# A macaron block on one core: the broadcast of the experts' biases behind the first five row blocks, the second weights' high parts on GpSimd, and a table load and a fold moved within the routing stage

## The chip, the core and the metric

The kernel runs on one core of a Trainium2 chip. The metric is the device time of one execution in microseconds; the time before is the median of three runs. The engines are called TensorE (PE in the rows, with its weight loads as PEld), VectorE (DVE), ScalarE (ACT), GpSimd (POOL) and SyncE (SP, which only issues transfers).

## The reference, cut to what matters

A token mixer stands between two passes of the same feed-forward network of experts: 4096 tokens of 256 channels, 15 experts of which each token takes three, and one shared expert for all.

```python
def _L0_ffn_ref(x, ...):                       # E, TOPK = 15, 3;  F = 256;  FS = 512
    scores = softmax(xt @ gate_w.T)
    topk_w, topk_idx = top_k(scores, TOPK)     # weights of a token normed to sum 1
    h = einsum('td,efd->etf', xt, fc1_w) + fc1_b
    xh, g = h[..., :F], h[..., F:]
    a = gelu(g) * xh * geglu_mult
    y = einsum('etd,te->td', einsum('etf,edf->etd', a, fc2_w) + fc2_b, comb)
    ys = (gelu(gs) * xs * s_geglu_mult) @ s_fc2_w.T + s_fc2_b      # the shared expert
    return y + ys
x = x + 0.5 * ffn(layernorm(x))
x = x + attn(layernorm(x))
x = x + 0.5 * ffn(layernorm(x))
```

## The kernel before, in words

There are five stages, one after the other: routing and experts of the first feed-forward pass (tag `m1`), the mixer, and routing and experts of the second (tag `m2`, the same code). Between stages all engines meet at a barrier. Each engine runs its own list of instructions in order, with waits on semaphores between them; the order within an engine is written out by hand.

**Routing** (`route`, line 153). The tokens come in eight chunks of 512. For each chunk the statistics (VectorE, `stats`), the square root (ScalarE, `deviation`, line 624), the normalization (two of four tiles on ScalarE, `norm`, line 628, two on GpSimd, line 340), the transposes (TensorE, `turn_x`), the copy back (ScalarE, `turned`), the scores, their transpose (`scored`, `keep_logits`, lines 640 and 645) and the search for the three best experts (VectorE, `find`, line 421) follow each other, with the chunks staggered: ScalarE's loop at line 706 has twelve steps, and step `c` handles the logits of chunk `c - 4`, the root of `c`, the normalization of `c - 1`, the copy of `c - 2` and the scores of `c - 3`. In step 6 ScalarE also runs `fold_high` (line 651): four activations that multiply the shared expert's second weights by their scale, and one that rounds them to the matrix unit's shorter format. In step 7 it loads the table for Exp (line 712), which `soft_part(0)` needs in step 9.

Then the shared expert runs chunk by chunk. TensorE multiplies four column blocks `f` per chunk (`fc1`), ScalarE takes the GELU (line 687), VectorE the product; after block 1 of the next chunk TensorE does the second product (`fc2`). Every float32 product is made of three products of rounded high parts and low rests; the high parts are copies into the rounded format on ScalarE, the low ones subtractions on VectorE. `fold_low` (VectorE, line 532) and `fc2(0)` wait for the fold, and so does SP before it loads the experts' second weights over the shared ones (line 297). When all chunks are searched, VectorE computes positions (`count`, `place`), and GpSimd scatters the tokens' rows, 96 indirect transfers, to a buffer in memory sorted by expert (line 374), beside the shared expert's products. The shared expert's results leave through ScalarE's queue (`store`, line 668); the semaphore `s_out` counts them and is waited for only in the next stage.

**Experts** (`experts`, line 837). 110 blocks of 128 rows in eleven turns of ten; the first turn is written apart. SP loads the rows of block `b` into one of R = 5 buffers (line 890), from block 5 on when the buffer is free, and behind block 0 the biases of all 15 experts' second products, spread to 128 partitions (`b2`, line 892). ScalarE copies the expert's first weights (`copy_w`, line 919), the row's share and the transposed block (`copy_x`, line 928), and takes the GELU (`gelu`); TensorE transposes (`turn_x`, line 1041), multiplies (`fc1`, line 1049) and, two blocks later, multiplies by the second weights (`fc2_whole` in the first turn, line 1061; `fc2` with split parts in the others, line 1071). VectorE makes the row indices for the scatter (`meta`, line 976), which from block 5 on wait for the scatter of the block five before, then the products (line 985), the rests of the second weights (`w2_low`, line 1000) and the scaled result (`scale`, line 1007, whose first call waits for `b2`). In the first turn ScalarE also rounds the second weights of all experts, two experts behind each GELU (`w2_high`, line 950). GpSimd scatters each block's result with addition (line 903); its first scatter waits for `s_out`, since the stores fill the rows it adds to, and each scatter waits for the one two before it. TensorE leaves the first turn when all high and low parts are there (line 1095).

```python
for q in range(U):                              # ScalarE, the first turn
    copy_w(*at(h, q, 1), expert(act, words, q + 1))
    copy_x(*at(h, q, 1))
    gelu(h, q)
    for e in range(2 * q, min(2 * q + 2, E)):
        w2_high(e)
```

Of the kernel before, what the change touches and what calls it, by code (L numbers as in the profile page):

```python
# [86 lines left out]
def macaron_kernel(nc, x, mu_x, W_x1, W_x2, x_biasT, W_r, W_w1, W_w2, b_w2, W_k, W_v, W_g, u, gn_w, gn_b,  # L87
# [4 lines left out]
    with ctx:  # L92
# [60 lines left out]
        def route(tag, x_src, w1, w2, sums):  # L153
# [17 lines left out]
            with ExitStack() as sc:  # L171
# [451 lines left out]
                def _(act):  # L623
# [59 lines left out]
                    def turn(c):  # L683
                        for f in range(KFS):
                            act.wait_ge(s_h, c * KFS + f + 1)
                            after(act, s_a, c * KFS + f - 1)
                            act.activation(ge[:, f % 2, :], ph[f % 2][:, 1, :], ACT.Gelu,  # L687
                                           bias=bs1[:, KFS + f:KFS + f + 1]).then_inc(s_ge, 1)
                            if f == 1 and c + 1 < NC:
                                x_high(c + 1)  # L690
                            if f:
                                a_high(c, f - 1)
                            elif c:
                                a_high(c - 1, KFS - 1)
                            if f == 2 and c:
                                halve(c - 1)
                        if c:
                            store(c - 1)
                        if c == 0:
                            act.preload_act_table(ACT.Exp)  # L700
                            soft_part(1)
                            act.preload_act_table(ACT.Gelu)
# [3 lines left out]
                    for c in range(NC + 4):  # L706
# [4 lines left out]
                        if c == NC - 1:  # L711
                            act.preload_act_table(ACT.Exp)
# [11 lines left out]
                        if c == 6:  # L724
                            fold_high()
# [111 lines left out]
        def experts(tag, w1, w2, sums, s_out):  # L837
# [7 lines left out]
            with ExitStack() as sc:  # L845
# [39 lines left out]
                def _(sp):  # L885
                    for b in range(NB):
# [4 lines left out]
                        if b == 0:  # L891
                            sp.dma_start(b2[:, :], bcast(fc2_b.rearrange("e d -> (e d)"), 0, P)).then_inc(s_b2, 16)  # L892

                @block.gpsimd
                def _(pool):
                    for b in range(NB):
                        pool.wait_ge(s_meta, b + 1)
                        pool.wait_ge(s_ysb, b + 1)
                        if b == 0:
                            pool.wait_ge(s_out, 16 * NC)  # L900
# [17 lines left out]
                def _(act):  # L918
# [31 lines left out]
                    def w2_high(e):  # L950
                        act.activation(w2_of(w2s[0], e), w2_of(w2, e), ACT.Copy).then_inc(s_whi, 1)  # L951

                    def turn(h, first, last):
# [4 lines left out]
                        for q in range(U):  # L958
# [8 lines left out]
                            if first:  # L967
                                for e in range(2 * q, min(2 * q + 2, E)):
                                    w2_high(e)
# [1045 lines left out]
```

## Time and profile before

| | us |
|---|---|
| runs, median of three | 1518.14 |
| lowest and highest | 1517.38, 1519.72 |
| the profiled execution | 1517.09 |
| its span | 1515.4 |
| first routing stage | 0 to 195.7 |
| first expert stage | 195.7 to 519.6 |
| mixer | 519.6 to 980.3 |
| second routing stage | 980.3 to 1168.3 |
| second expert stage | 1168.3 to 1515.4 |

The profile is of one execution. The span runs from the first to the last instruction; 1.7 us lie around it. Busy shares over the whole span are TensorE 89%, VectorE 68%, ScalarE 60%, GpSimd 60%; they mix stages with different limits. A timeline row gives start, duration, engine, line, operation, output and inputs, the count of merged instructions, and in brackets how long the engine sat idle before it and what ended the wait. SPq and ACTq are the engines' queues of transfers.

### The profile page before, as it was taken

What the parts mean: (1) busy time and instruction counts of PE and PEld (TensorE: products, weight loads), DVE (VectorE), ACT (ScalarE), POOL (GpSimd) and SP (SyncE); (2) the same over time, 40 slices, a digit from 0 to 9 for tenths busy, and PEclk for the clock granted to TensorE, in tenths of its full rate; (3) what the DMA queues carried; (4) which work ended last, traced back from release to release, by engine and by line L of the source; (5) the groups of instructions that cost most, each with busy time, mean ns of one, the idle gap of its engine ahead of it and who ended that gap; (6) DMA issues with size and microseconds to landing.
All of it is one profiled execution on the core that took longest, in us unless ns stands there. A gap on an engine that the chain in (4) does not pass through costs nothing. (4 is left out here: it accounts for less than half of the span.)

```text
span 1515.4 us, 32174 instructions
## 1 busy us (share of the span) xinstructions
PE 1351.3 (89%) x9164; PEld 1099.1 (73%) x9165; DVE 1024.7 (68%) x2548; ACT 906.0 (60%) x2004; POOL 906.9 (60%) x744
## 2 busy tenths in 40 slices
PE   4999969999999588899999998559998899999991
PEld 3788869999999444444455554447887899999991
DVE  7766337666666438798899989376753666666661
ACT  6443358888888344455555545174333788888880
POOL 3477725555555435697788877325775355555552
PEclk9999989999999788999999999879999999999995
DMA  9455745666666521001211100235467456666556
GB/s 288 164 185 201 291 134 95 104 99 100 99 99 99 113 81 56 1 28 57 70 56 46 39 28 29 71 125 205 150 224 249 86 97 100 99 99 99 95 89 121
DMA packets 143881, 169.36 MB, mean 112 GB/s; under 512 B 21831, under 2 KB 128334, under 8 KB 142702
## 3 DMA queue, kind: packets, MB, share of 16 engines
q0 software_dynamic: 41808, 61.42, 23.1%
q1 hardware_dynamic: 93534, 98.44, 20.9%
q10 hardware_dynamic: 8448, 8.39, 1.6%
q8 instruction: 45, 0.74, 0.2%
q14 instruction: 46, 0.38, 0.1%
HBM read 92.28 MB, written 85.06 MB: 117 GB/s over the span
## 5 line engine op out<-in xcount | busy, mean ns | idle before, releaser
L1056 PE MATMUL m_eph<-m_exT,m_ew1s 128*128 128x128 f32 x3520 | 433.1, 277 | 1.8 <-ACT m_ew1s L922 1.3
L1056 PEld LDWEIGHTS m_eph<-m_exT,m_ew1s 128*128 128x128 f32 x3520 | 413.8, 193 | 3.8 <-issue 1.8
L374 POOL DMA_INDIRECT xg_scratch<-m_xg,m_pos x192 | 206.1, 1073 | 96.0 <-issue 76.7
L903 POOL DMA_INDIRECT sum_scratch<-m_ey,m_esidx x110 | 173.5, 1578 | 149.6 <-DVE m_esidx L981 97.4
L922 ACT ACTIVATE m_ew1s<-m_w 128x1028 f32 x220 | 233.2, 1060 | 19.3 <-issue 19.3
L989 DVE SCALAR_TENSOR_TENSOR m_eaT<-m_eph,m_ew1s,m_eaT 128x128 f32<-128x128 f32 x440 | 133.9, 346 | 132.1 <-ACT m_eaT L940 132.0
L1077 PE MATMUL m_epy<-m_ew2s,m_eaTs 128*128 x1224 | 195.2, 295 | 2.5 <-DVE m_ey L1013 2.5
L940 ACT ACTIVATE m_eaT<-m_eph,m_ew1s 128x128 f32<-128x128 f32 x440 | 137.3, 364 | 94.8 <-PE m_eph L1056 67.8
L1326 POOL TENSOR_TENSOR t_P<-t_S,t_rT 128x512 f32<-128x512 f32 x128 | 161.5, 1279 | 45.5 <-DVE t_S L1435 41.0
L777 PE MATMUL m_ph<-m_xTs,m_ws1s 128*128 128x512 f32 x768 | 179.1, 391 | 0.8 <-DVE m_aT L565 0.8
L1435 DVE TENSOR_TENSOR_SCAN t_S<-t_dec,t_S,t_psV 128x512 f32<-128x512 f32 x128 | 163.9, 1280 | 6.7
L777 PEld LDWEIGHTS m_ph<-m_xTs,m_ws1s 128*128 128x128 f32 x768 | 142.6, 188 | 30.7 <-DVE m_aT L565 1.7
L1077 PEld LDWEIGHTS m_epy<-m_ew2s,m_eaTs 128*128 128x128 f32 x1224 | 158.3, 190 | 2.9 <-issue 2.9
L903 POOL DMA_INDIRECT out_x<-m_ey,m_esidx x55 | 86.6, 1574 | 95.9 <-DVE m_esidx L981 60.0
L1303 POOL TENSOR_TENSOR t_xi<-t_tm,t_yT 128x512 f32<-128x512 f32 x80 | 86.2, 1091 | 60.5 <-DVE t_tm L1422 32.5
L903 POOL DMA_INDIRECT x_scratch<-m_ey,m_esidx x55 | 87.2, 1586 | 55.6 <-DVE m_esidx L981 34.5
L1838 PEld LDWEIGHTS t_psV<-ident,t_rep 128*128 128x128 f32 x512 | 58.7, 145 | 84.9 <-issue 67.0
L1013 DVE TENSOR_TENSOR m_ey<-m_epy,m_eb 128x256 f32<-128x256 f32 x220 | 91.4, 416 | 22.6 <-ACT m_eshare L925 18.1
L1838 PE MATMUL t_psV<-ident,t_rep 128*128 128x128 f32 x512 | 83.5, 288 | 22.5 <-DVE t_S L1435 13.5
L777 PE MATMUL m_py<-m_ws2s,m_aTs 128*128 128x256 f32 x768 | 101.1, 288 | 0.0
L1046 PE MATMUL m_epT<-ident,m_exg 128*128 128x128 f32 x440 | 85.5, 276 | 13.7 <-DMA m_exg<-xg_scratch 11.6
L687 ACT ACTIVATE m_ge<-m_ph,m_bs 128x512 f32<-128x512 f32 x64 | 44.0, 688 | 88.6 <-PE m_ph L777 88.6
(226 smaller groups left out, 2254.3 us busy)
## 6 DMA issues: line engine op xcount, KB each, us to landing
m_exg<-xg_scratch SPq DMA_DIRECT2D x220, 136.0 KB, 2.3
m_w<-in_fc_wT SPq DMA_DIRECT2D x30, 512.0 KB
t_part<-sum_scratch SPq DMA_DIRECT2D x16, 512.0 KB, 5.6
m_w<-in_fc_wT SPq DMA_DIRECT2D x30, 256.0 KB, 6.7
m_xg<-in_x SPq DMA_DIRECT2D x8, 512.0 KB, 7.4
sum_scratch<-m_xr ACTq DMA_DIRECT2D x8, 512.0 KB, 3.9
x_scratch<-t_x SPq DMA_DIRECT2D x8, 512.0 KB, 3.0
t_xr<-x_scratch SPq DMA_DIRECT2D x8, 512.0 KB, 4.0
```

Of the source, the lines that this page charges most:

```text
L374: pool.indirect_dma_start(out=xg_dram[:, :], out_offset=bass.IndirectOffsetOnAxis(ap=idx, axis=0), in_=rows, in_offset=None).then_inc(s_sc ...
L777: last = pe.matmul(dst, left(i, n), right(j, n), start=start and t == 0, stop=t == len(terms) - 1)
L903: pool.indirect_dma_start(out=sums[b % 2][:, :], out_offset=bass.IndirectOffsetOnAxis(ap=sidx[b % R][:, 0:1], axis=0), in_=y[b % R][:, :], ...
L922: act.activation(w1s[q % R][:, :], w1[:, bass.ds(e * W1, W1)], ACT.Copy).then_inc(s_w1, 1)
L940: last = act.activation(aT[q % 2][:, f, :], ph[q % 2][:, KF + f, :], ACT.Gelu, bias=w1s[q % R][:, b1 + KF + f:b1 + KF + f + 1])
L989: last = dve.scalar_tensor_tensor(aT[q % 2][:, f, :], ph[q % 2][:, f, :], w1s[q % R][:, b1 + f:b1 + f + 1], aT[q % 2][:, f, :], ALU.add, A ...
L1013: dve.tensor_tensor(y[q % R][:, :], py[q % 2][:, :], b2[:, bass.ds(e * D, D)], ALU.add).then_inc(s_yb, 1)
L1056: last = pe.matmul(ph[q % 2][:, f, :], w1s[q % R][:, k * 2 * F + f * P:k * 2 * F + (f + 1) * P], xT[q % 2][:, k, :], start=k == 0, stop=k ...
L1077: last = pe.matmul(py[q % 2][:, :], aTs[q % 2][:, i, k, :], w2s[j][:, bass.ds(e * (KF * D) + k * D, D)], start=t == 0, stop=t == len(terms ...
L1326: pool.tensor_tensor(Pr[v % 8][:, :], St[:, v, 0:C], rT[n % 2][:, :], ALU.mult).then_inc(S["P"], 1)
L1435: dve.tensor_tensor_scan(St[:, v, 1:C + 1], dec[n % 2][:, :], psV[v % 2][:, :], St[:, v, 0:1], ALU.mult, ALU.add).then_inc(S["S"], 1)
L1838: last = pe.transpose(psV[v % 2][:, i * P:(i + 1) * P], rep[v % 4][:, i, :], ident[:, :])
```

## The change

The diff has four parts, all in code that runs once in each feed-forward pass. `fold_high` moves from ScalarE's step 6 to behind the first GELU of the shared expert's first chunk. The Exp table load moves from step 7 to the end of step 8. `b2` is loaded behind row block 4 instead of behind block 0. The rounded copies of the experts' second weights are made by GpSimd, 15 copies ahead of all its scatters and behind its wait for `s_out`, in place of ScalarE.

```diff
--- before.py
+++ after.py
@@ -686,6 +686,8 @@
                             after(act, s_a, c * KFS + f - 1)
                             act.activation(ge[:, f % 2, :], ph[f % 2][:, 1, :], ACT.Gelu,
                                            bias=bs1[:, KFS + f:KFS + f + 1]).then_inc(s_ge, 1)
+                            if c == 0 and f == 0:
+                                fold_high()
                             if f == 1 and c + 1 < NC:
                                 x_high(c + 1)
                             if f:
@@ -708,8 +710,6 @@
                             keep_logits(c - 4)
                         if c < NC:
                             deviation(c)
-                        if c == NC - 1:
-                            act.preload_act_table(ACT.Exp)
                         if 1 <= c <= NC:
                             norm(c - 1)
                         if 2 <= c < NC + 2:
@@ -721,8 +721,8 @@
                             act.activation(ws1s[:, 0, :, :], ws1[:, :, :], ACT.Copy).then_inc(s_whi, 1)
                         if c == 5:
                             x_high(0)
-                        if c == 6:
-                            fold_high()
+                        if c == NC:
+                            act.preload_act_table(ACT.Exp)
                         if c == NC + 1:
                             soft_part(0)
                     act.preload_act_table(ACT.Gelu)
@@ -888,16 +888,17 @@
                         after(sp, s_meta, b - R + 1)
                         after(sp, s_share, b - R + 1)
                         sp.dma_start(xg[b % R][:, :], xg_dram[b * P:(b + 1) * P, :]).then_inc(s_in[b % R], 16)
-                        if b == 0:
+                        if b == R - 1:
                             sp.dma_start(b2[:, :], bcast(fc2_b.rearrange("e d -> (e d)"), 0, P)).then_inc(s_b2, 16)
 
                 @block.gpsimd
                 def _(pool):
+                    pool.wait_ge(s_out, 16 * NC)
+                    for e in range(E):
+                        pool.tensor_copy(w2_of(w2s[0], e), w2_of(w2, e)).then_inc(s_whi, 1)
                     for b in range(NB):
                         pool.wait_ge(s_meta, b + 1)
                         pool.wait_ge(s_ysb, b + 1)
-                        if b == 0:
-                            pool.wait_ge(s_out, 16 * NC)
                         after(pool, s_add[b % 2], 16 * (b // 2))
                         whole = sums[b % 2].shape[0] > T
                         pool.indirect_dma_start(
@@ -947,9 +948,6 @@
                         after(act, s_y, b - 1)
                         act.activation(aTs[q % 2][:, 0, :, :], aT[q % 2][:, :, :], ACT.Copy).then_inc(s_ahi, 1)
 
-                    def w2_high(e):
-                        act.activation(w2_of(w2s[0], e), w2_of(w2, e), ACT.Copy).then_inc(s_whi, 1)
-
                     def turn(h, first, last):
                         words = [word_of(act, h, 0)]
                         if first:
@@ -964,9 +962,6 @@
                             if not first or q >= U - 1:
                                 a_high(*at(h, q, -1))
                             gelu(h, q)
-                            if first:
-                                for e in range(2 * q, min(2 * q + 2, E)):
-                                    w2_high(e)
                         if last:
                             a_high(h, U - 1)
                     turns(act, turn)
```

## Rows read from the trace of the kernel before

**Rows 1.** The chain of waits that ended last, in order of time: start, duration in us, what.

```profile
1169.36 7.28 DMA m_exg<-xg_scratch
```

**Rows 2.** Busy table by stretch: us, busy us (x) of PE, PEld, DVE, ACT, POOL; PEclk; DMA share; GB/s.

```profile
198.20:204.13 5.93, 0.75 (x4) 0.35 (x2) 0.00 (x0) 1.33 (x2) 0.00 (x0) 0.50 0.96 373
...
1171.45:1176.69 5.24, 0.00 (x1) 0.00 (x1) 0.00 (x0) 1.33 (x2) 0.00 (x0) 0.78 0.94 373
...
1180.80:1183.87 3.07, 2.50 (x20) 2.26 (x19) 0.74 (x3) 3.04 (x8) 0.00 (x0) 0.93 0.15 40
1183.87:1204.92 21.05, 20.77 (x153) 19.10 (x154) 17.34 (x46) 19.81 (x48) 9.33 (x6) 1.00 0.39 67
```

**Rows 3.** Timeline, first expert stage: start us, us, engine line op out<-in xcount [idle before <-releaser].

```profile
196.10 0.43 SPq L892 DMA_DIRECT2D m_eb<-in_fc_b  x1
...
198.99 0.38 ACT L931 ACTIVATE m_exT<-m_epT 128x256 f32<-128x256 f32 x1 [0.84 <-PE m_epT L1046]
...
204.41 3.54 PEld L1056 LDWEIGHTS m_eph<-m_exT,m_ew1s 128*128 128x128 f32 x16
```

**Rows 4.** DMA issues by line, 195.7 to 205 and 1164 to 1178: KB, us to landing.

```profile
m_eb<-in_fc_b SPq DMA_DIRECT2D x1, 1920.0 KB, 7.6
...
out_x<-m_xr ACTq DMA_DIRECT2D x1, 512.0 KB, 3.4
```

**Rows 5.** Timeline, second expert stage, the first weight loads.

```profile
1176.96 3.54 PEld L1056 LDWEIGHTS m_eph<-m_exT,m_ew1s 128*128 128x128 f32 x16
```

**Rows 6.** Timeline, first turn of the second expert stage: TensorE's weight loads and ScalarE.

```profile
1196.00 1.86 PEld L1056 LDWEIGHTS m_eph<-m_exT,m_ew1s 128*128 128x128 f32 x16 [0.29 <-issue]
...
1196.34 1.15 ACT L951 ACTIVATE m_ew2s<-m_w 128x512 fp32r<-128x512 f32 x2
...
1198.87 1.86 PEld L1056 LDWEIGHTS m_eph<-m_exT,m_ew1s 128*128 128x128 f32 x16
```

**Rows 7.** Timeline of ScalarE in the first routing stage.

```profile
29.94 1.71 ACT L654 ACTIVATE m_w<-m_w,m_gms 128x256 f32<-128x256 f32 x4
31.67 1.06 ACT L656 ACTIVATE m_ws2s<-m_w 128x1024 fp32r<-128x1024 f32 x1
...
33.81 0.30 ACT L626 ACTIVATE m_sd<-m_mv,eps 128x4 f32<-128x4 f32 x1 [0.98 <-DVE m_mv L409]
34.13 1.28 ACT L712 ACT_TABLE_LOAD   x1
...
43.35 0.22 ACT L647 ACTIVATE m_w<-m_py 128x60 f32<-128x60 f32 x1 [1.09 <-PE m_py L759]
...
52.69 0.69 ACT L687 ACTIVATE m_ge<-m_ph,m_bs 128x512 f32<-128x512 f32 x1 [2.69 <-PE m_ph L777]
```

**Rows 8.** Timeline, how each routing stage ends: last scatter, last store.

```profile
192.73 0.96 POOL L374 DMA_INDIRECT xg_scratch<-m_xg,m_pos  x1 [0.30 <-issue]
...
1167.40 0.38 ACTq L670 DMA_DIRECT2D out_x<-m_xr  x1
```

**Rows 9.** Groups of GpSimd by line and form: xcount | busy us, mean ns | idle before.

```profile
L1326 POOL TENSOR_TENSOR t_P<-t_S,t_rT 128x512 f32<-128x512 f32 x128 | 161.5, 1279 | 45.5 <-DVE t_S L1435 41.0 <-PE t_psO L1848 4.3
...
L344 POOL TENSOR_SCALAR m_xg<-m_xg,m_rs,m_nb 128x256 f32<-128x256 f32 x32 | 17.7, 562 | 48.0 <-DVE m_nb L418 47.9
...
L1267 POOL MEMSET t_headsum<- 128x240 f32 x1 | 0.3, 303 | 2.8 <-POOLq L845 2.8
```

**Rows 10.** Timeline: GpSimd at the end of the first expert stage, VectorE around block 5.

```profile
510.52 1.55 POOL L903 DMA_INDIRECT sum_scratch<-m_ey,m_esidx  x1 [0.94 <-DVE m_ey L1016]
...
515.28 1.55 POOL L903 DMA_INDIRECT sum_scratch<-m_ey,m_esidx  x1 [1.28 <-DMA sum_scratch<-m_ey,m_esidx]
...
1196.06 0.21 DVE L981 SCALAR_TENSOR_TENSOR m_esidx<-m_exg,filled,spare_row 128x1 int32<-128x1 int32 x1
...
1196.48 0.61 DVE L989 SCALAR_TENSOR_TENSOR m_eaT<-m_eph,m_ew1s,m_eaT 128x128 f32<-128x128 f32 x2 [0.21 <-ACT m_eaT L940]
```

**Rows 11.** One line, L1435: durations in ns min/median/max, first and last start.

```profile
L1435 DVE TENSOR_TENSOR_SCAN t_S<-t_dec,t_S,t_psV x128: 1278/1280/1284, 569.6 to 952.5; 128x512 f32<-128x512 f32 x128
```

## The prediction, made before the changed kernel was run

> **What bounds the kernel now.** I read the chain of waits first, because it says which stretch sets the end. It runs through the second expert stage from its first microseconds, and its first long piece is no computation but a load, 7.28 us of waiting for rows of `m_exg` [rows 1]. So the start of an expert stage lies on the path, and there are two such stages, separated by barriers; what each saves at its start comes off the end. The busy table shows that start: in the first stage TensorE works 0.75 us of 5.93 and in the second nothing of 5.24, while the DMA engines are 96% and 94% busy [rows 2]. The timeline names the load. SP issues row block 0, then the broadcast of `b2`, then row blocks 1 and on. `b2` is 1,920 KB and takes 7.6 us to land [rows 3, 4]; block 1 stands behind it in SP's queue. ScalarE has block 0 transposed and copied at 198.99 + 0.38 = 199.37, but the first `fc1` loads weights only at 204.41 [rows 3]; in the second stage TensorE has transposed block 0 by 1171.45 and the first `fc1` loads at 1176.96 [rows 2, 5]. After that the first ten blocks are shared by TensorE and ScalarE: one block has a TensorE gap of 0.29 us in front of its `fc1`, the next has none and follows after 1198.87 - 1196.00 = 2.87 us [rows 6]; seven blocks take 21.05 us, not 7 x 2.87 = 20.1 [rows 2]. ScalarE's two copies of `w2` cost it 1.15 us in each of these blocks [rows 6].
>
> The routing stages end differently. The first ends with GpSimd's last scatter at 192.73, whose chain begins with the first positions; the second ends with TensorE's last products and the store issued at 1167.40 [rows 8].
>
> **The change, part by part.** *Table load and fold in routing (twice).* The Exp table load of 1.28 us stands in front of normalization 6, which could otherwise start at 34.13 [rows 7]; behind it come TensorE's transposes, the logits and VectorE's search, and so the positions. At its new place it stands in front of the copy at 43.35, which has waited 1.09 us for TensorE [rows 7]. So 1.28 goes and 1.28 - 1.09 = 0.19 comes: 1.1 us. The fold's five activations, 1.71 + 1.06 us with one overlap, free nothing where they were: ScalarE waits there until 33.81 for VectorE's statistics anyway. Where they go, ScalarE waits 2.69 us for TensorE's second `fc1` [rows 7]; the fold needs about 2.7, so it fits with nothing left, and what would be late by tenths is GELU 1, which VectorE takes up only behind the positions. VectorE's low half and SP's weight loads, which wait for the fold, come after. In the second routing stage I take the same 1.1. Sum: **2.2 us**.
>
> *`b2` behind block R - 1 (twice).* Blocks 1 to 4 move ahead of it, 136 KB each; at the 373 GB/s of [rows 2] that is 0.4 us a block. Block 1 then lands before block 0 has been copied, and the first `fc1` can follow that copy by 0.1 us: 199.45 for 204.41. In the second stage 1171.45 + 0.38 for the copy [rows 3] + 0.1 is 1171.95 for 1176.96. That is 5.0 us each, **10.0**. Who is late next? `b2` itself: in the second stage store, five blocks and `b2` are some 3.2 MB, at 373 GB/s 8.6 us from the stage's start near 1168.8, so it lands near 1177.4; VectorE needs it for block 0's bias, not before the third `fc1` has ended, 1176.4 (below) + 1.86 = 1178.3. In the first stage the margin is larger. SP's load of block 5, behind `b2`, is wanted one block later still. Cost nil.
>
> *The clock.* The first `fc1` ran at the low level (1.2 GHz) in both stages, 3.54 us for 16 weight loads, where the same 16 take 1.86 at the high level [rows 3, 5, 6]. In the second stage the granted clock still averages 0.78 over the gap [rows 2]: it was high when TensorE stopped and fell in the gap that now goes. I count 3.54 - 1.86 = 1.7 us there. In the first stage the clock is 0.50 before and during the gap; between nothing and 1.7 I take half, 0.8. **2.5 us.**
>
> *Second weights on GpSimd.* ScalarE loses 30 copies. The third `fc1` came 3.07 us after the second, because two copies stood ahead of its own weights on ScalarE; TensorE's loads fill 2.26 of that [rows 2], so 0.8 goes. The seven blocks behind go from 21.05 to 20.1, 0.95 more. Twice 1.75: **3.5 us**.
>
> GpSimd's copy is not in the trace. Bounds for one 128x512: below, a fill without input, 0.303 for 128x240 or 0.65 in proportion, and as part of it is fixed I go down to 0.5; above, the two-input product of that shape, 1.279 [rows 9]. Nearest is the one-input `tensor_scalar`, 0.562 for half the columns [rows 9]: I take **1.0**, just under twice that, for the fixed part. The GPSIMD Engine Reference of the Trainium skill, section 3.1, holds a body of at most two operations bound by its port at 1.03 cycles an element, an estimate of 0.44 us plus dispatch; by it the stall below would be nil.
>
> The added wait: GpSimd first waits for the last store, and 15 copies and all scatters queue behind it. In the first stage the store has landed before the stage begins at 195.7, in the second it lands 3.4 us after 1167.40 [rows 4, 8], near 1170.8. The copies then end at 210.7 and 1185.8, and VectorE, which takes them in order, is never the earlier: it wants the first pair only behind the second `fc1`, and a pair for each block of 2.87. But the first row's scatter, ready some microseconds before that, waits too. VectorE's index for block 5 needs that scatter landed (buffers are five deep); from its start a scatter takes until it lets the next but one go, 515.28 - 510.52 = 4.8 us [rows 10]. So the index may run at 1185.8 + 4.8 = 1190.6. The third `fc1`, at 1183.87, moves by 5.0 + 1.7 + 0.8 to 1176.4, block 5's to 1176.4 + 3 x 2.87 = 1185.0. The index came 3.2 us behind that `fc1`, now 1188.2; its product ends 1.0 later, and that is 1.8 before TensorE needs it [rows 6, 10]. Stall 1190.6 - (1188.2 + 1.8) = **0.6 us** in the second stage. In the first, where the copies start with the stage, the same sum leaves 2.9 us over: nil. At 1.28 a copy the stalls are 4.8 and 1.3; below 0.96 none.
>
> **Sum:** 2.2 + 10.0 + 2.5 + 3.5 - 0.6 = 17.6 us. The profiled execution took 1517.09 (span 1515.4), 1.05 under the median of the runs, 1518.14; I take the gain off the median: **1500.5 us**.
>
> **Rivals.** *VectorE and GpSimd hold each other up.* The low half of `w2` on VectorE reads two operands from SBUF while GpSimd copies. Row against: VectorE's scans run 1278 to 1284 ns each, 128 of them, whether or not GpSimd multiplies beside them; row for: GpSimd's own products are 1279 on average beside them [rows 9, 11]. VectorE is busy 17.34 of 21.05 us in these blocks [rows 2], 0.4 a block under the new 2.87. If every low half waited for a whole copy, two a block, that is 1.6 us in three blocks of the second stage and two of the first: at most 8 us, 1508.5; with half a copy, 3 us, 1503.5. The Trainium skill says this of the chip outright (SBUF — State Buffer, Summary: rules for kernel authors): when a VectorE instruction with two SBUF inputs meets a GpSimd one that reads SBUF, the later fully blocks. The scans' constancy does not bear that out.
>
> *The copies are slow, and the kernel is slower.* The place is VectorE's index for block 5, behind the first scatter. With a copy of p us the stalls are 15p - 14.4 and 15p - 17.9; they eat the 18.2 us of gain at p = 1.68. At 2.0 they are 27.7 together: 1527.6. For it: nothing in the trace shows GpSimd writing this rounded type. Against: even two inputs cost 1.279 for this shape.
>
> *The load order changes nothing.* If `b2` and the blocks shared the engines from the start, block 1 would land no sooner: 10.0 and 2.5 fall away, 1513.0. Against: block 1, issued right behind `b2`, landed only when `b2` had.
>
> **How the numbers follow.** Forecast 0.73, port 0.15, slow copies 0.08, load order 0.04. Range: without stall and with the full clock gain in the first stage 18.2 + 0.9, or 1499.0, with 0.8 for the spread of runs **1498**; above, copies at 1.28 and no clock gain in the first stage cost 5.5 + 0.8, 1506.8, and the port rival reaches 1508.5: **1509**. About 0.2% of this kernel, 3.0 us, is what a measurement tells from no change. Faster takes in forecast, port and load order, 0.92; slow copies are 0.02 within 0.2% (p from 1.58 to 1.78) and 0.06 slower.
>
> **What would show it.** Right: `b2` issued after five row blocks; no gap of 5 us in front of the second transpose; the first `fc1` of the second stage in 1.9 us; 15 GpSimd copies near 1.0 us, from the stage's start in the first stage and some 2.5 us later in the second; blocks at 2.87 us. Wrong: a VectorE gap in front of index 5 above 3 us; low halves above 1 us; VectorE waiting for `b2` at its first bias add; the second routing stage not shorter by 1 us.

## The result, and the profile after

The changed kernel took 1497.30 us in the median of 4 runs (1490.28 to 1499.80), the kernel before 1518.93 beside it: a ratio of 0.9863, 95% interval 0.9819 to 0.9907. The forecast was 1500.5, a ratio of 0.988 to the median shown. Two later sets of runs of the same two kernels gave 0.9874 (0.9846 to 0.9902) and 0.9905 (0.9870 to 0.9940). So the kernel is faster by about 1 to 1.4%; the forecast was 1.2%.

The profiled execution after took 1490.28 us, the fastest of its four, and it must not be laid beside the 1517.09 of before without a look at the stages, since their 27 us include something that the change did not do. Each stage is cut at the same instruction in both traces (the first row load of an expert stage, the mixer's memset of [rows 9], GpSimd's first instruction of the second routing stage; the end of the span is read to 0.1 us):

| us | routing 1 | experts 1 | mixer | routing 2 | experts 2 |
|---|---|---|---|---|---|
| before | 195.70 | 323.90 | 460.67 | 187.99 | 347.14 |
| after | 194.03 | 315.04 | 453.39 | 187.06 | 339.08 |
| difference | -1.67 | -8.86 | -7.28 | -0.93 | -8.06 |

The mixer, in which the change touches nothing, gave 7.28 us of it. The busy table of before and after, from the mixer's 70th to its 120th microsecond, shows what differs (columns: us, busy us of PE, PEld, DVE, ACT and POOL with their counts, PEclk, DMA share, GB/s):

```profile
589.60:639.60 50.00, 44.17 (x179) 20.75 (x178) 43.62 (x55) 25.18 (x44) 35.14 (x29) 0.90 0.13 43
```

```profile
579.07:629.07 50.00, 44.82 (x202) 22.46 (x202) 45.35 (x59) 27.98 (x49) 40.03 (x34) 1.00 0.14 43
```

At a granted clock of 0.90 TensorE did 179 matmuls there, at 1.00 it did 202. Whether the change brings that is a question for the runs below; first the rows that answer to the forecast. The timeline of the changed kernel at the start of the first expert stage, to set beside [rows 3]:

```profile
194.03 2.25 SPq L890 DMA_DIRECT2D m_exg<-xg_scratch  x5
194.03 2.42 PEld L1096 LDWEIGHTS m_epy<-ident 128*128 128x128 f32 x12 [6.03 <-issue]
194.05 8.44 POOL L898 CAST m_ew2s<-m_w 128x512 fp32r<-128x512 f32 x15 [2.01 <-POOLq L171]
...
196.32 1.24 SPq L892 DMA_DIRECT2D m_eb<-in_fc_b  x1
...
197.82 1.86 PEld L1051 LDWEIGHTS m_eph<-m_exT,m_ew1s 128*128 128x128 f32 x16 [0.46 <-issue]
...
199.82 1.86 PEld L1051 LDWEIGHTS m_eph<-m_exT,m_ew1s 128*128 128x128 f32 x16
...
201.92 1.86 PEld L1051 LDWEIGHTS m_eph<-m_exT,m_ew1s 128*128 128x128 f32 x16
...
207.70 1.93 POOL L904 DMA_INDIRECT sum_scratch<-m_ey,m_esidx  x1 [5.22 <-DVE m_ey L1011]
```

Five row blocks go out in 2.25 us, the broadcast of the biases behind them, and the first `fc1` loads its weights 3.79 us into the stage, in 1.86 us; before it was 204.41 - 195.70 = 8.71 us into it, in 3.54. GpSimd's 15 copies start with the stage and take 8.44 us, 0.56 each, and the first scatter comes only after GpSimd has been idle for 5.22 us: it waits for its row, not for the copies. The second expert stage:

```profile
1149.52 2.56 SPq L890 DMA_DIRECT2D m_exg<-xg_scratch  x5
...
1151.94 9.34 POOL L898 CAST m_ew2s<-m_w 128x512 fp32r<-128x512 f32 x15 [6.82 <-DMA out_x<-m_xr]
1152.12 0.43 SPq L892 DMA_DIRECT2D m_eb<-in_fc_b  x1
...
1153.52 1.86 PEld L1051 LDWEIGHTS m_eph<-m_exT,m_ew1s 128*128 128x128 f32 x16 [0.33 <-issue]
...
1159.01 1.80 DVE L999 TENSOR_TENSOR m_ew2s<-m_w,m_ew2s 128x512 fp32r<-128x512 f32 x2
...
1160.73 0.56 DVE L976 SCALAR_TENSOR_TENSOR m_esidx<-m_exg,filled,spare_row 128x1 int32<-128x1 int32 x1
...
1162.27 0.42 DVE L1008 TENSOR_TENSOR m_ey<-m_epy,m_eb 128x256 f32<-128x256 f32 x1 [0.35 <-DMA m_eb<-in_fc_b]
...
1162.99 1.29 DVE L999 TENSOR_TENSOR m_ew2s<-m_w,m_ew2s 128x512 fp32r<-128x512 f32 x2
...
1164.01 1.77 POOL L904 DMA_INDIRECT out_x<-m_ey,m_esidx  x1 [2.72 <-DVE m_ey L1011]
```

Here the copies wait for the last store and begin 2.42 us into the stage (the forecast had 2.5), take 0.62 each on average, and again end 2.7 us before the first row is ready. The biases come 0.35 us late for VectorE's first use of them, and nothing waits for that. The pair of low halves at 1159.01, beside the copies, takes 1.80 us; the next, after them, 1.29.

The blocks that stood at 21.05 us in [rows 2], as the busy table of after:

```profile
1157.62:1177.71 20.09, 20.09 (x155) 19.02 (x154) 17.91 (x46) 13.58 (x35) 12.80 (x10) 1.00 0.53 119
```

Seven blocks in 20.09 us, 2.87 each; ScalarE is busy 13.58 us where it was 19.81, and TensorE shows no idle time in them. In the first routing stage, against [rows 7], ScalarE's timeline reads:

```profile
40.24 1.28 ACT L725 ACT_TABLE_LOAD   x1
41.70 0.22 ACT L647 ACTIVATE m_w<-m_py 128x60 f32<-128x60 f32 x1 [0.17 <-PE m_py L759]
...
48.25 1.70 ACT L654 ACTIVATE m_w<-m_w,m_gms 128x256 f32<-128x256 f32 x4
49.98 1.06 ACT L656 ACTIVATE m_ws2s<-m_w 128x1024 fp32r<-128x1024 f32 x1
51.04 0.69 ACT L687 ACTIVATE m_ge<-m_ph,m_bs 128x512 f32<-128x512 f32 x1
```

The table fills the wait in front of the copy of the logits, which has 0.17 us left of 1.09, and the fold fills the one in front of the next GELU: that GELU follows it without a gap.

### The profile page after: what moved, and what is told of

Its sections match the earlier page's. It is cut to its first block and busy times, and to the rows that moved or that the text cites. A ratio compares the mean times of both kernels' runs of the same rounds, so it can differ in the third digit from the quotient of the medians.

```text
span 1488.6 us, 32174 instructions
## 1 busy us (share of the span) xinstructions
PE 1340.0 (90%) x9164; PEld 1093.4 (73%) x9165; DVE 1024.4 (69%) x2548; ACT 891.9 (60%) x1974; POOL 922.6 (62%) x774
## 5 line engine op out<-in xcount | busy, mean ns | idle before, releaser
L923 ACT ACTIVATE m_ew1s<-m_w 128x1028 f32 x220 | 233.2, 1060 | 19.3 <-issue 19.3
L1008 DVE TENSOR_TENSOR m_ey<-m_epy,m_eb 128x256 f32<-128x256 f32 x220 | 91.7, 417 | 23.0 <-ACT m_eshare L926 18.1
L1833 PE MATMUL t_psV<-ident,t_rep 128*128 128x128 f32 x512 | 83.2, 287 | 21.4 <-DVE t_S L1430 12.4
L777 PEld LDWEIGHTS m_py<-m_ws2s,m_aTs 128*128 128x128 f32 x768 | 96.0, 191 | 0.0
L992 DVE TENSOR_TENSOR m_eaTs<-m_eaT,m_eaTs 128x256 fp32r<-128x256 f32 x204 | 86.2, 423 | 13.6 <-ACT m_eaTs L949 10.6
```

The lines of the kernel that those rows point to most:

```text
L777: last = pe.matmul(dst, left(i, n), right(j, n), start=start and t == 0, stop=t == len(terms) - 1)
L923: act.activation(w1s[q % R][:, :], w1[:, bass.ds(e * W1, W1)], ACT.Copy).then_inc(s_w1, 1)
L1008: dve.tensor_tensor(y[q % R][:, :], py[q % 2][:, :], b2[:, bass.ds(e * D, D)], ALU.add).then_inc(s_yb, 1)
L1833: last = pe.transpose(psV[v % 2][:, i * P:(i + 1) * P], rep[v % 4][:, i, :], ident[:, :])
```

## The experiments

All runs of the kernel before that stood beside these lie between 1508.3 and 1524.6 us, those of the changed kernel between 1488.8 and 1504.9: for either kernel one execution differs from another by up to 1%. The median of the kernel before was itself 1518.93, 1513.10, 1516.25 and 1516.65 in the four sets. Single parts are therefore read from stage lengths, each of one execution per single edit. These are all the profiled executions, in us; a star marks the stages in which an edit of that run acts:

| | routing 1 | experts 1 | mixer | routing 2 | experts 2 |
|---|---|---|---|---|---|
| before | 195.70 | 323.90 | 460.67 | 187.99 | 347.14 |
| before again | 195.84 | 324.06 | 461.12 | 187.92 | 347.46 |
| after | 194.03* | 315.04* | 453.39 | 187.06* | 339.08* |
| after, second | 193.09* | 314.96* | 460.93 | 190.15* | 340.17* |
| after, third | 195.91* | 315.40* | 461.65 | 187.28* | 340.66* |
| bias load alone | 197.29 | 318.08* | 461.70 | 188.28 | 340.25* |
| copies alone | 195.35 | 321.65* | 461.69 | 188.28 | 345.73* |
| table alone | 194.90* | 324.32 | 460.71 | 187.09* | 347.08 |
| fold alone | 195.46* | 323.97 | 456.06 | 188.34* | 347.47 |
| table and fold | 194.51* | 323.58 | 453.17 | 186.88* | 347.46 |
| all but the copies | 193.46* | 316.90* | 461.74 | 187.03* | 341.07* |
| after, copies twice | 195.02* | 321.90* | 455.81 | 189.36* | 347.61* |
| after, copies three times | 195.30* | 331.62* | 456.39 | 187.57* | 358.22* |
| biases in GpSimd's queue | 195.08 | 323.19* | 460.69 | 188.14 | 347.50* |

**The bias load alone.**

```diff
-                        if b == 0:
+                        if b == R - 1:
                             sp.dma_start(b2[:, :], bcast(...)).then_inc(s_b2, 16)
```

> The kernel before with one edit: the load of the second biases is issued behind the last of the five row loads. Stage lengths are taken between the same instructions as for the two kernels; before had 323.90 us in the first expert stage, 347.14 in the second, 460.65 in the mixer, 195.70 and 188.01 in the routing stages. The theory (the rows wait 5.0 us for the load, and the stage's first matmuls then run at the low clock) expects each expert stage shorter by 5.0 for the load and by about 1.7 for the clock: about 317.2 and 340.4, nothing in the routing stages, so about 1505.5 us. The rival that the load is hidden anyway expects 323.9 and 347.1. The rival that the clock gives nothing back expects 5.0 a stage, 1508.5 us. On the mixer: if the 7.28 us that it lost in the changed kernel, which does not touch it, are an effect of the shorter stage ahead of it, it is near 453 us here too; if they differ from run to run, it may be anywhere from 453 to 461.

Measured: expert stages of 318.08 and 340.25 us, 5.89 and 7.21 less than the medians of the five executions with the old expert stages (323.97 and 347.46). That is 13.1 us, the largest part of the whole gain, and the rival that it was hidden falls. The whole time fell less: 1506.45 us in the median of 7 against 1513.10, a ratio of 0.9952 (0.9932 to 0.9972), or 4 to 10 us. In the profiled execution the first routing stage and the mixer, in which nothing was edited, took 1.6 and 1.0 us more than in that of before; whether this is the rest of the difference in the other runs is not shown. The start of the first expert stage in the timeline:

```profile
201.08 2.70 PEld L1056 LDWEIGHTS m_eph<-m_exT,m_ew1s 128*128 128x128 f32 x16 [0.46 <-issue]
...
203.92 1.86 PEld L1056 LDWEIGHTS m_eph<-m_exT,m_ew1s 128*128 128x128 f32 x16
...
207.06 1.86 PEld L1056 LDWEIGHTS m_eph<-m_exT,m_ew1s 128*128 128x128 f32 x16 [1.10 <-ACT m_ew1s L922]
...
213.13 1.86 PEld L1056 LDWEIGHTS m_eph<-m_exT,m_ew1s 128*128 128x128 f32 x16 [0.30 <-issue]
...
228.12 1.86 PEld L1056 LDWEIGHTS m_eph<-m_exT,m_ew1s 128*128 128x128 f32 x16
```

The first `fc1` takes 2.70 us here, between the two prices: half the clock's gain, just what the forecast took. The rows also show what the copies cost once the load is out of the way: 1.10 us in front of the third `fc1`, for which TensorE waits on ScalarE, then 0.3 in front of every second one. From the second to the third it is 3.14 us, in the changed kernel 201.92 - 199.82 = 2.10; the seven blocks behind take 21.06, in the changed kernel 20.09. Together 2.0 us a stage.

**The copies alone, and all but the copies.** The first moves only `w2_high` from ScalarE to GpSimd; the second is the changed kernel with that part undone:

```diff
                 def _(pool):
-                    pool.wait_ge(s_out, 16 * NC)
-                    for e in range(E):
-                        pool.tensor_copy(w2_of(w2s[0], e), w2_of(w2, e)).then_inc(s_whi, 1)
                     for b in range(NB):
...
```

> The kernel before with one edit: GpSimd instead of ScalarE copies the high parts of the second weights; the load of the biases stays behind the first row load. The theory expects 0.9 to 1.75 us less in each expert stage, so a time lower by 1.8 to 3.5 us, seven blocks of the first turn at 2.87 us instead of 3.01, and no wait for the first scatter, since the copies (0.56 to 0.62 us each) end before the first row is ready to scatter. The rival that the GpSimd copies hold VectorE up expects stages that are no shorter, or longer by up to 4 us, with VectorE's operations in the first 9 us of a stage lengthened to twice their time or more.

> The changed kernel with one edit undone: ScalarE copies the high parts of the second weights again, in the first turn, as before; the moved load, the table and the folded weights stay as changed. The theory expects each expert stage 1.2 to 1.75 us longer than in the changed kernel (about 316.5 and 340.6), routing as in the changed kernel (194.0 and 187.1), and a time higher by 2.4 to 3.5 us. The rival that ScalarE has room for the copies in these blocks expects stages equal to those of the changed kernel within 0.4 us.

Measured: alone, the stages are 2.32 and 1.73 us shorter than the medians; undone, they are 1.86 and 1.99 us longer than those of the changed kernel's first execution (315.04 and 339.08, whose first `fc1` run at the high clock like those of this run). All four lie near the 1.75 of the forecast, and the rival of ScalarE having room falls. The whole times do not show their size. The copies alone took 1514.75 against 1513.10, ratio 1.0010 (0.9995 to 1.0024): nothing gained. With the copies undone it is 1505.25 us where the changed kernel, beside it, had 1496.89, with 6 runs each: 8.4 us, twice the 3.85 of the stages. Part of this goes with the clock: all 12 runs with the copies alone had a mean granted clock of 0.947 to 0.952, while the 18 of before beside them fall into nine of 1508.3 to 1512.3 us at 0.953 to 0.956 and nine of 1513.9 to 1518.1 at 0.950 to 0.953. So this part rests on the stages. In the timeline of the copies alone the load's place is to be seen as before, in front of the second transpose; from the third on (209.98) the `fc1` follow at 2.87 us without gaps:

```profile
203.83 0.29 PEld L1041 LDWEIGHTS m_epT<-ident,m_exg 128*128 128x128 f32 x2 [5.63 <-DMA m_exg<-xg_scratch]
204.10 3.54 PEld L1051 LDWEIGHTS m_eph<-m_exT,m_ew1s 128*128 128x128 f32 x16
```

**The changed kernel again, and the kernel before again**, unaltered.

> The changed kernel again, unaltered, beside the single edits. Expected: routing stages of 194.0 and 187.1 us, expert stages of 315.0 and 339.1 us, within 0.5 us. If the mixer's 7.28 us are an effect of the change, its mixer is again near 453 us and the time near 1490; if they are a clock that varies from run to run, the mixer lies between 453 and 461 and the runs between 1490 and 1500 us.

> The changed kernel a third time, for its stages in another execution: routing 193 to 194 and 187 us (190 once), expert stages 315.0 and 339.1 to 340.2, the mixer anywhere from 453 to 461 us, and where the mixer is short, a granted clock that stays at 1.00 between its 70th and 120th microsecond.

> The kernel before once more, unaltered, for its stages in another execution. If the mixer's clock varies from run to run whatever the kernel, its mixer lies between 453 and 462 us; that only the changed kernel can have 453 expects 460 to 462 again. Expert stages 323.9 and 347.1 within 0.7 us, routing 195.3 to 197.3 and 188.0 within 0.5.

Measured: with the same code the mixer came out at 460.93 and 461.65 us, and in the kernel before again at 461.12. And in the run with the table and the fold alone, whose expert stages are the old ones, it was 453.17. That run's busy table, from the mixer's 70th to its 120th microsecond, is that of the changed kernel's first execution:

```profile
588.09:638.09 50.00, 44.82 (x201) 22.55 (x202) 45.34 (x59) 28.15 (x49) 40.01 (x34) 1.00 0.13 43
```

So a short mixer needs neither the moved load nor the copies, and the change does not ensure it. Four executions lie between 455 and 457 or at 453 besides the changed kernel's first, and nearly the whole clock was granted in these 50 us in each (0.99 or 1.00). By the starts of VectorE's scans (L1435 of before), the first execution after was 0.5 us ahead of the kernel before at the mixer's 78th microsecond and 6.1 at its 132nd. The third execution had 0.97 in the 50 us and still 461.65: it was 3.3 us behind at the 78th and 0.7 ahead at the 132nd. What decides the clock the runs do not show. All five short mixers are of kernels with the moved fold, of which eight were profiled; none of the six without it had one. The two groups of whole times of the kernel before, some 5 us apart, look like a mixer that is short in some of its executions too, but no profile of one shows it, and that the fold has no part in it stays open.

Not all came as expected: the third execution's first routing stage took 195.91 us for 193 to 194, and the second execution's second routing stage 190.15 for 187.1. In the latter, and in the 189.36 of the copies done twice, the granted clock of the stage's first 40 us was 0.67 and 0.69, where the kernel before and the first execution of the changed one had 0.75.

The second expert stage differs between the three executions of the changed kernel, by 1.6 us, and here the rows name the place. The first `fc1` of the third execution:

```profile
1160.26 1.38 PEld L1096 LDWEIGHTS m_epy<-ident 128*128 128x128 f32 x12 [2.17 <-issue]
...
1164.28 3.49 PEld L1051 LDWEIGHTS m_eph<-m_exT,m_ew1s 128*128 128x128 f32 x16 [0.29 <-issue]
```

It ran at the low level, as before the change, while its weights came no later. TensorE went into the stage at full clock (the 12 warm-up loads took 1.38 us) and fell within it; in the first execution the warm-up ran low (2.33 us) and the first `fc1` high. That is no rule: with the copies done twice both ran high (1.29 and 1.87 us). The forecast's 1.7 us for the clock in the second stage came in one of three executions, and in the first stage, where it counted half, in all three (1.86 to 1.97 us). Of the seven profiled executions with the load behind the rows, five had the second stage's first `fc1` at the high clock.

**The routing edits.** The table alone, the fold alone, and both:

```diff
-                        if c == NC - 1:
-                            act.preload_act_table(ACT.Exp)
...
+                        if c == NC:
+                            act.preload_act_table(ACT.Exp)
```

```diff
-                        if c == 6:
-                            fold_high()
...
+                            if c == 0 and f == 0:
+                                fold_high()
```

> The kernel before with one edit: the Exp table is loaded one turn later in routing. The fold of the second weights, the load of the biases and the copies of the second weights stay as before. The theory expects each routing stage shorter by 1.1 us, and the first by up to 2.6 as the three kernels with both routing edits show it (194.03, 193.09 and 193.46 us against 195.70, 197.29 and 195.35 without); expert stages as before (323.9 and 347.1 within 0.7). The rival that the table was hidden, and that the moved fold brought the gain, expects 195.3 to 197.3 and 188.0 to 188.3 as before.

> The kernel before with one edit: the fold of the second weights moves behind the first GELU of routing's second half. The theory expects routing stages as before (195.3 to 197.3 and 188.0 to 188.3 us): the fold fits into a wait and frees nothing where it was. The rival that the fold held the statistics up expects routing shorter by 1 to 2.7 us here.

> The kernel before with the two routing edits alone (Exp table later, fold later). The table alone took 0.8 to 0.95 us off each routing stage and the fold alone nothing. If the parts add, the first routing stage is 194.8 to 195.0 us and the second 187.1; if the moved fold brings something only with the table gone, the first is 193.1 to 194.0 as in the three kernels that have both. Expert stages as before, 323.9 and 347.3 within 0.7.

Measured: table 194.90 and 187.09 us, fold 195.46 and 188.34, both 194.51 and 186.88; ratios 0.9985, 0.9993 and 0.9982, whose intervals all hold 1. Over all executions the median of routing is 194.70 with the moved table (8 executions) and 195.58 without (6), and 187.19 against 188.21 in the second: 0.88 and 1.02 us, for 1.1 forecast each. The fold brings nothing by itself, as forecast. In the second stage this is clear but for the two at low clock; in the first the single executions overlap, since its length varies by 2 to 3 us with the same code, and the 193.09 that looked like more lies within that.

**Slower copies.** The forecast's turning point was the price of a GpSimd copy from which on the first scatter, behind the copies, holds up VectorE's index of block 5. Repeating each copy raises that price:

```diff
...
                     for e in range(E):
+                        for n in range(2):
+                            pool.tensor_copy(w2_of(w2s[0], e), w2_of(w2, e)).then_inc(s_again, 1)
+                            pool.wait_ge(s_again, 2 * e + n + 1)
                         pool.tensor_copy(w2_of(w2s[0], e), w2_of(w2, e)).then_inc(s_whi, 1)
```

> The changed kernel with each of GpSimd's 15 copies done three times in a row, the first two waited for by GpSimd, so that a weight costs about 1.75 us instead of 0.56 to 0.62 us. The theory of the stall (the first scatter stands behind the copies, and VectorE's index for block 5 behind that scatter) expects the first expert stage longer by 15 x 1.75 - 16.7 = 9.6 us and the second by 15 x 1.85 - 14.5 = 13.3 us, up to 2 us more each if TensorE's clock falls in the gap, with VectorE's index of block 5 idle for about that long. The rival that the scatters have room (the copies take their place without holding the blocks) expects both stages as in the changed kernel, 315.0 and 339 to 340 us; the rival that copies hold VectorE up by sharing its port expects low halves above 1.2 us instead of 0.65 all through the copies.

> The changed kernel with each of GpSimd's copies done twice. With the copies done three times, a weight took 1.915 us where VectorE's low halves were not running, 2.15 us on average, and the stages grew by 16.6 and 18.5 us. Twice is 1.24 us undisturbed, 18.6 us for 15, and 2 to 2.5 us more for the three pairs of low halves that run beside them: about 21 us. The theory of the stall then expects the first expert stage longer by 21 - 16.7 = 4.3 us and the second by 21 - 14.5 = 6.5 us, and up to 1.7 us each on top where the clock falls in the gap. Without the mutual delay of copies and low halves it expects 1.9 and 4.1 us. The rival that the long gap of the last run came from the mutual delay alone, and not from the scatters behind the copies, expects no VectorE gap in front of the index of block 5.

Measured: three times, the stages are 16.6 and 19.1 us longer than in the changed kernel's first execution (where, as here, both first `fc1` ran at the high clock), and the kernel takes 1533.80 us, a ratio of 1.0126 (1.0067 to 1.0184) to before: slower than before, by the rival's mechanism. VectorE and TensorE in the first expert stage:

```profile
215.37 2.10 DVE L1002 TENSOR_TENSOR m_ew2s<-m_w,m_ew2s 128x512 fp32r<-128x512 f32 x2
231.62 0.22 DVE L979 SCALAR_TENSOR_TENSOR m_esidx<-m_exg,filled,spare_row 128x1 int32<-128x1 int32 x1 [14.15 <-DMA sum_scratch<-m_ey,m_esidx]
```

```profile
232.48 3.49 PEld L1054 LDWEIGHTS m_eph<-m_exT,m_ew1s 128*128 128x128 f32 x16 [14.93 <-issue]
```

VectorE stands for 14.15 us until the first scatter has landed, TensorE for 14.93, and the `fc1` behind runs at the low clock, 3.49 us for 1.86. The expectation had a price of 1.75 us a weight, and so too little. The 15 weights took from 195.32 to 227.54, 2.15 each, and with that its formulas give 32.2 - 16.7 = 15.5 and 32.2 - 14.5 = 17.7 us, plus 1.6 for the clock: 17.1 and 19.3, for 16.6 and 19.1 measured. Twice, the copies ran for 21.7 us in the first stage and 22.2 in the second; the formulas give 5.0 and 7.7 us, with the clock (3.19 and 3.47 us in the late `fc1`) 6.3 and 9.3, and the stages grew by 6.9 and 8.5. VectorE stood for 3.83 and 6.55 us in front of the index of block 5, so the rival without such a gap falls. The kernel took 1512.48, ratio 0.9985 (0.9957 to 1.0013): no gain left that the runs can tell from none.

Why 2.15? GpSimd's rows of the first expert stage, three times, show two copies and one more for each weight; of the rows here the upper two run beside no low half, the lower two beside the pair shown above:

```profile
201.07 1.29 POOL L899 CAST m_ew2s<-m_w 128x512 fp32r<-128x512 f32 x2
202.43 0.62 POOL L901 CAST m_ew2s<-m_w 128x512 fp32r<-128x512 f32 x1
...
215.24 1.69 POOL L899 CAST m_ew2s<-m_w 128x512 fp32r<-128x512 f32 x2
217.00 0.95 POOL L901 CAST m_ew2s<-m_w 128x512 fp32r<-128x512 f32 x1
```

Alone, a weight takes 1.92 us (201.07 to the start of the next at 202.99). From 215.37 to 217.47 VectorE takes 2.10 us for its pair of low halves instead of 1.29, and GpSimd needs 1.69 and 0.95 for the same copies, 2.65 to the next weight at 217.89. The two engines hold each other up, by 0.8 us in a pair and 0.7 in a weight. That is the mechanism of the first rival, and it is real, if a little weaker than the expectation's rival had it: 1.05 us a low half, not above 1.2. It is not quite one at a time: in 2.10 us the two did 1.29 us of VectorE's work and about 1.4 of GpSimd's (2.10 less the 0.7 lost). The Trainium skill (SBUF — State Buffer, Summary: rules for kernel authors) has the later of the two fully blocked; these rows agree that the two engines' instructions block each other, for most of the overlap, not all of it.

**The biases in GpSimd's queue.** Does the row load wait for its place in SP's queue, or for the engines that move the bytes? The kernel before, with the load issued by GpSimd:

```diff
                         sp.dma_start(xg[b % R][:, :], ...).then_inc(s_in[b % R], 16)
-                        if b == 0:
-                            sp.dma_start(b2[:, :], bcast(...)).then_inc(s_b2, 16)
...
                 def _(pool):
+                    pool.dma_start(b2[:, :], bcast(...)).then_inc(s_b2, 16)
```

> The kernel before with one edit: GpSimd issues the load of the biases at the stage's start, in its own queue, instead of SP between the row blocks. If what cost the rows 5 us was their place in SP's queue, the two queues share the engines, the five blocks (0.7 MB) land within about 3.7 us of the start, and the expert stages come out 4 to 6 us shorter, 318 to 320 and 340 to 343. If the engines serve what was issued first, the rows stand behind the load as before and the stages stay at 323.9 and 347.3, or grow by up to 2 us, since row block 0 is then late too.

Measured: 323.19 and 347.50 us, as before; ratio 0.9993 (0.9968 to 1.0019). The timeline of the first expert stage:

```profile
195.61 0.60 POOL L894 DMA_DIRECT2D m_eb<-in_fc_b  x1 [2.54 <-POOLq L171]
...
195.94 0.43 SPq L890 DMA_DIRECT2D m_exg<-xg_scratch  x1
...
198.18 0.29 PEld L1045 LDWEIGHTS m_epT<-ident,m_exg 128*128 128x128 f32 x2 [0.25 <-issue]
...
205.09 0.29 PEld L1045 LDWEIGHTS m_epT<-ident,m_exg 128*128 128x128 f32 x2 [3.70 <-DMA m_exg<-xg_scratch]
```

Blocks 0 and 1, issued before the biases, come through. Block 2, issued by SP's queue at 195.94, 0.33 us behind them, is transposed only at 205.09. A queue of its own did not help: here too the rows stood behind the large transfer that was issued before them.

## Why the prediction was right, point by point

Stage by stage (medians of the executions with and without the edits; the forecast's terms in brackets): routing 0.88 and 1.02 us [1.1 each]; first expert stage 323.97 - 315.04 = 8.93 [5.0 + 0.8 + 1.75 = 7.55]; second 347.46 - 340.17 = 7.29 [5.0 + 1.7 + 1.75 - 0.6 = 7.85]. The sum is 18.1 us, the forecast's 17.6. That it came within 0.5 is in part luck: the first expert stage gave 1.4 more than forecast, the second 0.6 and routing 0.3 less. The mixer's 7 us are not in it, and make the median of a few runs differ by more than any one of the terms: 21.6, 16.2 and 14.5 us in the three sets.

*The load order*, 5.0 each and the largest term, held, and its reading of the path too: block 0's copy and then nothing but the row of block 1. The load alone gave 5.89 and 7.21 us, the forecast 5.8 and 6.7 with the clock. Its account of who is late next was off: it had the biases land 9.1 us behind the second stage's first row load (1177.4 - 1168.26), and they landed 12.4 behind it, 9.8 after their own issue. VectorE waited 0.35 us for them, which the forecast had set as a sign of being wrong; it was without effect, since the `fc1` beside it stay 2.87 us apart.

*The clock* is the term with the wrong sizes in both stages, in opposite directions. In the first stage the half, 0.8, came out as the whole, 1.6 to 1.7; in the second the whole, 1.7, came out as 1.7 once and 0.1 twice. In both, the level was read off one execution, and it differs there from one execution to the next.

*The copies*: 1.75 forecast; 1.7 to 2.3 from the stages, 2.0 from the rows of the bias load alone. The third `fc1` gave 1.04 where 0.8 stood, the blocks behind 0.97 where 0.95 stood.

*The stall* is the step that failed: minus 0.6 in the second stage, nothing measured in any execution of the changed kernel. Its mechanism was right, as the slower copies show, and its constants, 14.4 and 17.9, stand within a microsecond of what three copies a weight give (32.2 - 19.1 + 1.6 = 14.7 and 32.2 - 16.6 + 1.6 = 17.2). The copy was mis-sized: 1.0 us, drawn from a one-input `tensor_scalar` of half the columns at 0.562; the copy of twice the columns took 0.56. The lower of its bounds, 0.5, was the near one, and its sign of being right, copies near 1.0 us, did not come. The estimate by the Trainium skill's page (GPSIMD Engine Reference, section 3.1), 0.44 us plus dispatch, was nearer than the row, and its verdict, no stall, was the one that came. At 0.62 the copies leave some 5 us before the stall begins.

*The port rival* (0.15) was right on the mechanism and wrong on the meeting. I argued against it from the scans, and that argument does not hold: one of a scan's two large inputs, `t_psV`, lies in PSUM, while the rival is about an instruction with both in SBUF, as the low half has them. The low halves go from 1.29 to 2.10 us a pair beside copies. In the changed kernel the first stage's copies are over at 202.5 and its first low half starts at 203.31, and in the second stage one pair is hit (1.80 us), with the `fc1` around it still 2.87 us apart. *Slow copies* (0.08) and *load order without effect* (0.04) did not come.

The first median, 1497.30 us, lies 3.2 us below the forecast of 1500.5 and 0.7 below the lower end of the range, 1498; the ratios of the two later sets, times the 1518.14 of before, give 1499.0 and 1503.7, inside it. The range left out the executions from 1488.8 to 1496 us. It reckoned the spread of runs at 0.8 us, from three runs that happened to lie within 2.3 us; here it was some 16 us for either kernel. The sign it set for the second routing stage, not shorter by 1 us, was drawn too close: 1.02 over all executions, 0.93 in the first.

## What to carry to other kernels

A large transfer that is wanted late belongs behind the small ones that are wanted first, in time and not only in queue: another queue did not get the rows past it. Work handed to an idle engine has a budget that can be read from the trace before, the time until the first instruction behind it is really needed; within it the copies cost nothing, twice as slow they left no gain that the runs can tell from none. And a stage that no edit touches is the measure of what one execution is worth: here it moved by 8 us.

## What the runs showed that was not expected

The mixer ran 453 to 462 us with the same code, and most of the difference arose in a stretch of some 50 us where the clock was granted at 0.90 in some executions and 1.00 in others, and the first `fc1` of the second expert stage took 1.86 or 3.5 us at the same place. A GpSimd copy of 128x512 into the rounded type took 0.56 us, less than half of a two-input product of that size [rows 9]. VectorE's smallest instruction, the index of one column, took 0.56 us at 1160.73 behind such a pair, beside the copies, where it takes 0.21 or 0.22 in most other blocks.
